# Edge sort in steps of 26 columns, rows marked by one-input operations, sums cleared in parts

## What was changed

A step of the sort takes 26 columns instead of 13, so there are 32 steps of doubled operations. ScalarE scales 13 of the 26 columns (8 of 13 before). The one-hot lanes of the two buffers now lie in two places, one of them in `big`. Each step multiplies two blocks of z instead of one. The list operation and the row operations stand at other places in the step. The rows passed are marked by three operations with one tensor and one scalar per partition, instead of one with two broadcast tensors. The clearing DMA is cut into parts, one behind each store of z rows; ScalarE clears the columns between `clear_at` and `sorting_end`, and VectorE's memset ends at `clear_at`.

```diff
--- before.py
+++ after.py
@@ -81,15 +81,15 @@
     BIAS = 32768
     SLOTS = 24
     RING = (16, 12)
-    BT = 13
+    BT = 26
     BY_BN, XSET = 25, 4
-    Z_AT, ZR = 6, 8
+    Z_AT, ZR, ZS = 3, 8, 2
     MR = 14
     BY_POOL = (0, 3)
     FIRST = 12
     DIGIT = 64
     ROWS_T = TC + 4
-    BY_ACT = 8
+    BY_ACT = 13
     NCH = 7
     PR = 8
     H_ENDS = (9, 18, 27, 36, 43, 47, NB)
@@ -128,9 +128,8 @@
         src_i, dst_i = (arena[:, i * TW:(i + 1) * TW].bitcast(I32) for i in range(2))
         pairs = arena[:, 2 * TW:6 * TW].bitcast(F16).rearrange("p (a t q) -> p a t q", a=4, q=2)
         high, low, lane_of, col_of = (pairs[:, i, :, :] for i in range(4))
-        hot_lane = arena[:, 0:BT * P].bitcast(F16).rearrange("p (r t m) -> p r t m", r=2, t=BT)
         is_col = arena[:, 6 * TW:6 * TW + BT * HI].bitcast(F16).rearrange("p (r t m) -> p r t m", r=2, t=BT)
-        assert BT * P <= 2 * TW and 6 * TW + BT * HI <= SLOTS * W1 + 2 * D
+        assert BT * P // 2 <= 2 * TW and 6 * TW + BT * HI <= SLOTS * W1 + 2 * D
         free = node[:, :, :].rearrange("p b d -> p (b d)")
         taken = 0
@@ -231,9 +230,13 @@
         codes_at = at
         code_f = carve_sort(TW)
         hot_col = carve_sort(BT * 2 * HI).bitcast(F16).rearrange("p (r t a m) -> p r t a m", r=2, t=BT, a=2)
+        clear_at = max(codes_at + 2 * NT, codes_at + TW)
+        hot_lane = [a.bitcast(F16).rearrange("p (t m) -> p t m", t=BT)
+                    for a in (arena[:, 0:BT * P // 2], carve_sort(BT * P // 2))]
         sorting_end = at
+        assert clear_at < sorting_end
         assert codes_at + 2 * NT <= sorting_end
-        assert PR == ZR and 2 * KD * D + ZR * D <= 6 * KD * D and Z_AT + NB < TW // BT
+        assert PR == ZR and 2 * KD * D + ZR * D <= 6 * KD * D and Z_AT + -(-NB // ZS) < TW // BT
         XAT = -(-taken // D)
         x_rows = node[:, XAT:NB, :]
         x_sets = [range(b, min(b + XSET, BY_BN)) for b in range(0, BY_BN, XSET)]
@@ -243,7 +246,7 @@
         x_slot = {b: i % 3 * XSET + j for i, blocks in enumerate(x_sets) for j, b in enumerate(blocks)}
         z_sets = [range(b, min(b + 4, NB)) for b in range(0, NB, 4)]
         x_turned = node[:, :, :].rearrange("p b (k m) -> p b k m", k=KD)
-        starts_two = small[0:NB2, 0:3 * C].bitcast(F16).rearrange("p (j c q) -> p j c q", j=3, q=2)
+        starts_kept = small[0:NB2, 0:3 * C].rearrange("p (j c) -> p j c", j=3)
         jumps = small[0:NB2, 4 * C:10 * C].bitcast(F16).rearrange("p (j c h d) -> p j c h d", j=3, h=2, d=2)
         end_of = small[0:NB2, 10 * C:10 * C + 1]
         ci = big[:, codes_at:codes_at + NT].bitcast(I32)
@@ -379,7 +382,7 @@
         s_strip = sem("row_strip_made")
         s_earlier = sem("chunk_masks_made")
         s_cnt = sem("counts_summed")
-        s_nrow = sem("totals_and_rows_needed_made")
+        s_nrow = sem("totals_rows_and_units_made")
         s_row0 = sem("totals_carried_first_rows_summed")
         s_digit = sem("base_digits_made")
         s_based = [sem(f"base_digits_moved_{i}") for i in range(2)]
@@ -400,7 +403,6 @@
         s_lowp = sem("low_part_copied")
         s_list = sem("chunk_listed")
         s_region = sem("region_constants_made")
-        s_unit = sem("whole_tiles_and_units_made")
         s_unit_sum = sem("region_sums_made")
         s_kept = sem("sums_of_units_kept")
         s_jump = sem("row_jumps_and_ends_made")
@@ -409,6 +411,7 @@
         s_dest = sem("list_rows_made")
         s_scat = [sem(f"rows_scattered_{i}") for i in range(2)]
         s_cleared = sem("sums_cleared_by_dma")
+        s_blank = sem("sums_cleared_by_act")
         s_xt = [sem(f"x_columns_in_{i}") for i in range(2)]
         s_xpad = sem("x_pad_set")
         s_seg = sem("segments_made")
@@ -535,10 +538,18 @@
             e.wait_ge(s_xpad, 1)
             e.dma_start(x_turned[:, NB - 1, :, 0:LAST], x_cols_last).then_inc(s_xt[1], 16)
             e.wait_ge(s_pick, NB)
-            times, over = divmod(NB * W2 - sorting_end, NTR)
-            e.dma_start(acc[:, sorting_end:NB * W2 - over].rearrange("p (n w) -> p n w", w=NTR),
-                        local.unsqueeze(1).to_broadcast([P, times, NTR])).then_inc(s_cleared, 16)
-            e.dma_start(acc[:, NB * W2 - over:NB * W2], local[:, 0:over]).then_inc(s_cleared, 16)
+
+        times, over = divmod(NB * W2 - sorting_end, NTR)
+        clear_cut = [times * i // len(z_sets) for i in range(len(z_sets) + 1)]
+        clear_parts = [i for i in range(len(z_sets)) if clear_cut[i + 1] > clear_cut[i]]
+
+        def sp_clear(e, i):
+            n = clear_cut[i + 1] - clear_cut[i]
+            at_ = sorting_end + clear_cut[i] * NTR
+            e.dma_start(acc[:, at_:at_ + n * NTR].rearrange("p (n w) -> p n w", w=NTR),
+                        local.unsqueeze(1).to_broadcast([P, n, NTR])).then_inc(s_cleared, 16)
+            if i == clear_parts[0]:
+                e.dma_start(acc[:, NB * W2 - over:NB * W2], local[:, 0:over]).then_inc(s_cleared, 16)
         def sp_x_rows(e, i):
             blocks, at_ = x_sets[i], i % 3 * XSET
@@ -665,7 +676,7 @@
             e.wait_ge(s_nrow, 2)
             e.matmul(ps[4][0:NB2, 0:C], below_b[0:NB2, :], small_t[0:NB2, 3, :], start=True, stop=True).then_inc(s_row0, 1)
             pe_centre(e, 1)
-            e.wait_ge(s_unit, 1)
+            e.wait_ge(s_nrow, 3)
             e.matmul(ps[5][0:NB2, 2:4], below_b[0:NB2, :], block_t[0:NB2, 0:2], start=True, stop=True).then_inc(s_unit_sum, 1)
             e.matmul(ps[5][0:NB2, 4:6], ones[0:NB2, 0:NB2], block_t[0:NB2, 0:2], start=True, stop=True).then_inc(s_unit_sum, 1)
             e.wait_ge(s_earlier, 7)
@@ -688,20 +699,20 @@
             for k in range(TW // BT):
                 c, t = divmod(k, TH // BT)
                 r = k % 2
+                if t == 1 and c < C:
+                    pe_rows(e, c)
                 e.wait_ge(s_hlane, k + 1)
                 e.wait_ge(s_hcola, BY_ACT * (k + 1))
                 e.wait_ge(s_hcold, 2 * (k + 1))
                 if c >= 2 and t == 0:
                     e.wait_ge(s_list, c - 1)
                 for u in range(BT):
-                    m = e.matmul(ps[4 + c % 2][:, 0:2 * HI], hot_lane[:, r, u, :],
+                    m = e.matmul(ps[4 + c % 2][:, 0:2 * HI], hot_lane[r][:, u, :],
                                  hot_col[:, r, u, :, :].rearrange("p a m -> p (a m)"),
                                  start=(t == 0 and u == 0), stop=(t == TH // BT - 1 and u == BT - 1))
                 m.then_inc(s_sorted, 1)
-                if t == 1 and c < C:
-                    pe_rows(e, c)
-                if Z_AT <= k < Z_AT + NB:
-                    pe_z(e, k - Z_AT)
+                for b in z_at(k - Z_AT):
+                    pe_z(e, b)
             e.wait_ge(s_z, NB)
             for i in range(2):
                 for j in range(TJ):
@@ -714,6 +725,10 @@
                     if i and j in (0, TJ - 1):
                         m.then_inc(s_listT, 1)
+        def z_at(i):
+
+            return range(ZS * i, min(ZS * i + ZS, NB)) if i >= 0 else range(0)
+
         def pe_centre(e, k):
             if k == 0:
                 e.wait_ge(s_wg, 48)
@@ -737,7 +752,7 @@
             m.then_inc(s_zP, 1)
         def pe_rows(e, c):
-            e.wait_ge(s_passed, c + 1)
+            e.wait_ge(s_passed, 3 * (c + 1))
             if c:
                 e.wait_ge(s_dest, c)
             for g in range(GG):
@@ -777,14 +792,23 @@
                 e.wait_ge(s_iscol, k + 1)
                 if k >= 2:
                     e.wait_ge(s_sorted, k - 1)
+                made_before = z_at(k - Z_AT - 1)
                 for u in range(BY_ACT):
                     e.activation(hot_col[:, r, u, 0, :], is_col[:, r, u, :], ACT.Copy,
                                  scale=code_f[:, t0 + u:t0 + u + 1]).then_inc(s_hcola, 1)
-                if t == 1 and c:
+                    if u == BY_ACT // 2:
+                        for b in made_before[0:1]:
+                            act_z(e, b)
+                if t == 0 and c:
                     act_low(e, c - 1)
-                if 0 < k - Z_AT <= NB:
-                    act_z(e, k - Z_AT - 1)
+                for b in made_before[1:]:
+                    act_z(e, b)
             act_low(e, CC - 1)
+            blank = sorting_end - clear_at
+            for a in range(0, blank, 4 * P):
+                n = min(4 * P, blank - a)
+                e.activation(acc[:, clear_at + a:clear_at + a + n],
+                             ones[:, 0:1].to_broadcast([P, n]), ACT.Copy, scale=0.0).then_inc(s_blank, 1)
         def act_stats(e, i):
             blocks = x_sets[i]
@@ -960,21 +984,21 @@
                     e.wait_ge(s_hcold, 2 * (k - 1))
                 e.tensor_tensor(paired(is_col[:, r, :, :]), counted(BT, HI), across(col_of, t0, BT, HI),
                                 ALU.is_equal).then_inc(s_iscol, 1)
+                if t == 1 and c:
+                    dve_list(e, c - 1)
                 if k >= 2:
```

(28 more changed lines are left out.)

## The computation

```python
x = x + gnn(layernorm(x), edge_index=(src, dst))   # x: 6250 x 256, 106250 edges
x = x + moe(layernorm(x))                          # 6 experts, the best 2

def gnn(X, edge_index, W_root, W_neigh, b):
    row, col = edge_index
    denom = max(segment_sum(1, row), 1)
    neigh_mean = segment_sum(X[col], row) / denom
    H = relu(X @ W_root + neigh_mean @ W_neigh + b)
    gg = segment_sum(abs(H[row] - H[col]) ** 2, row) / denom
    return tanh(gg)
```

## The kernel as it stood

| what | before |
|---|---|
| time, median of 3 (lowest to highest) | 3369.09 us (3353.32 to 3370.18) |
| profiled execution: its time, its span | 3366.67 us, 3364.9 us |
| PE, VectorE, ScalarE, GpSimd busy in the span | 73%, 59%, 25%, 60% |
| the two passes, on the chain that ended last (PE L1276, DVE L1317) | 35%, 13% |
| edge sort, scatters and lists up to the first pass | about 110 to 311 us of the span |
| VectorE and GpSimd busy in 190 to 230 us | 39.93 us, 34.82 us |
| granted TensorE clock, mean | 0.799 |

### One profiled run, no edit

The page is one execution under the profiler, slowest core; times in us unless marked ns, Lnnn a source line. Parts: engine busy times, 40 slices in busy tenths (PEclk is TensorE's granted clock), DMA queues, the critical chain, the costliest instruction groups (busy, mean ns, idle before and its releaser), DMA issues.

```text
span 3364.9 us, 32393 instructions
## 1 busy us (share of the span) xinstructions
PE 2467.6 (73%) x8893; PEld 1401.9 (42%) x8893; DVE 1996.8 (59%) x5195; ACT 857.9 (25%) x2400; POOL 2017.0 (60%) x2054
## 2 busy tenths in 40 slices
PE   7584666666566666663887887887887887898887
PEld 4463343334333333341333332332333333688776
DVE  8995444445444444446666666666666667665444
ACT  8792000000000000004222222222222223454343
POOL 3487666666666666656665666666666663223554
PEclk7696676767777776766888888888888888899989
DMA  3633333333333333325333233332332334333433
GB/s 109 196 61 66 91 92 91 93 90 92 91 91 92 90 94 90 94 83 188 89 90 89 87 92 90 89 94 85 89 91 86 90 92 136 98 115 98 132 114 120
DMA packets 171846, 332.87 MB, mean 99 GB/s; under 512 B 42752, under 2 KB 107756, under 8 KB 171410
## 3 DMA queue, kind: packets, MB, share of 16 engines
q0 software_dynamic: 99792, 247.98, 26.1%
q1 hardware_dynamic: 71874, 82.82, 7.5%
HBM read 280.07 MB, written 41.35 MB: 96 GB/s over the span
## 4 chain that ended last, share of the span: by engine, by line
PE 46%; DVE 20%; issue 13%; another core or an unknown queue 10%; DVEq 6%; DMA 2%; ACT 1%; POOL 1%; SPq 0%; ACTq 0%; POOLq 0%
PE ps L1276 35%; DVE big L1317 13%; PE ps L2150 6%; DVEq L1286 6%; PE ps L2125 3%; DVE graph L1311 2%; PE ps L1327 1%; DVE big L969 1%; DVE arena L961 1%; PE ps L2093 1%; DMA xn_table<-late 1%; PE ps L2173 0%; DVE big L841 0%; DMA big<-node 0%
## 5 line engine op out<-in xcount | busy, mean ns | idle before, releaser
L1276 PE MATMUL ps<-arena,graph 128*128 128x258 f32 (+3 forms) x3956 | 1752.4, 605 | 699.5 <-issue 343.1
L1317 DVE TENSOR_TENSOR big<-ps,big 128x258 f32 (+1 forms) x1978 | 1102.9, 558 | 786.6 <-remote 370.5
L1276 PEld LDWEIGHTS ps<-arena,graph 128*128 128x128 f32 (+1 forms) x3956 | 805.3, 228 | 1633.9 <-issue 853.5
L1242 POOL DMA_INDIRECT arena<-h_table,graph x842 | 796.9, 946 | 450.1 <-PE ps L1276 176.3
L1242 POOL DMA_INDIRECT arena<-xn_table,graph x842 | 796.8, 946 | 416.9 <-PE ps L1276 169.9
L1311 DVE TENSOR_SCALAR graph<-iota,graph 128x128 f32<-128x128 f32 x1684 | 499.7, 297 | 293.4 <-issue 209.5
L1255 ACT ACTIVATE arena<-arena 128x256 f32<-128x256 f32 x842 | 348.3, 416 | 885.7 <-DMA arena<-h_table,graph 823.3
L1373 ACT ACTIVATE node<-late 128x256 f32<-128x256 f32 x49 | 19.6, 412 | 1204.6 <-DVE late L1357 1204.0
L1680 POOL DMA_INDIRECT arena<-xn_table,node x109 | 115.5, 1060 | 249.9 <-PE ps L2093 159.2
L635 POOL DMA_INDIRECT edge_list<-big x64 | 136.3, 2130 | 45.3 <-issue 45.0
L1745 DVE TENSOR_TENSOR big<-ps,node 128x256 f32<-128x256 f32 x109 | 46.1, 423 | 175.7 <-PE ps L2125 117.6
(11 more groups left out here) (330 smaller groups left out, 1658.8 us busy)
## 6 DMA issues: line engine op xcount, KB each, us to landing
y_table<-big SPq DMA_DIRECT2D x53, 256.0 KB
arena<-xn_table,graph POOLq DMA_INDIRECT x842
arena<-h_table,graph POOLq DMA_INDIRECT x842
big<-graph SPq DMA_DIRECT2D x1, 8480.0 KB, 47.2
xn_table<-late SPq DMA_DIRECT2D x12, 512.0 KB
late<-h_table SPq DMA_DIRECT2D x12, 512.0 KB
xn_table<-big SPq DMA_DIRECT2D x12, 512.0 KB
result<-big SPq DMA_DIRECT2D x12, 512.0 KB
```

What stands on the lines that cost most here:

```text
L1242: e.indirect_dma_start(out=row, out_offset=None, in_=table, in_offset=bass.IndirectOffsetOnAxis(ap=idx[:, t:t + 1], axis=0)).then_inc(s_ro ...
L1276: e.matmul(out_, hot[part, g % HOTS, :], moving, start=True, stop=True).then_inc(s_sum[i], 1)
L1317: e.tensor_tensor(block, ps[a % BANKS][:, 0:width], block, ALU.add)._wait_ge(s_sum[i], a + 1).then_inc(s_add[i], 1)
```

## Expected

The prediction took GpSimd's queue of 64 scatters, not the sort, to set the end where the change acts. 3369 us less 13 for the scatters and 1 after the memset's 0.7 us gave 3355 us, range 3332 to 3388.

## Measured

Run time stayed within half a per cent, up by 0.4%.

| | before | after |
|---|---|---|
| time, median (lowest to highest) | 3363.01 us (3353.32 to 3372.44) | 3377.59 us (3367.06 to 3386.42) |
| ratio of after to before, 95% interval | | 1.004 (1.0031 to 1.005) |
| last list operation of the sort ends | 275.6 us | 269.1 us |
| last scatter is issued | 290.3 us | 301.2 us |
| first one-hot operation of the first pass | 313.5 us | 323.6 us |

The kernel became 0.4% slower, about 14.6 us. In the traces the sort ends 6.5 us earlier and the scatters, which need its lists, end 10.9 us later. Of these 10.9 us, 10.1 are still there when the first pass begins. The rest of the 16.9 us between the two profiled spans (3364.9 and 3381.8 us) came up at the end, in the expert tiles, where no work was changed; one trace each does not tell it from the run-to-run spread.

The account below looks back on a forecast made before the run.

Parts of the forecast that it names:

- The scatters, not the sort, set the end: Sort stage: GpSimd's queue of 64 scatters bounds it; VectorE's last list operation is over some 15 us before the last scatter.
- The sort ends about 20 us earlier: Sort on VectorE: halved step count, new marking and clear in parts together end it about 20 us earlier.
- 5 us from fewer operations: VectorE in the sort: half as many operations, each nearly proportional in time to its elements, save about 5 us in all.
- 3 us from the marking: VectorE in the sort: marking the passed rows the new way saves perhaps 3 us.
- The clear in parts removes a 7.5 us stall: ScalarE in the sort: it waited 7.5 us for a z store behind the 8480 KB clear; cutting the clear removes this.
- I take 2.2 us a scatter: GpSimd from 130 us: 64 scatters end near 273 us instead of 290, 17 us less, of which 13 are counted.
- counter-forecast: Scatters tied to VectorE's 4.2 us steps: about 30 out at sort end, near 3395 us; slower by over 0.5% given 0.18.
- The memset before the first pass shrinks by 0.7 us: VectorE's memset on the path, 6.57 us for 7814 columns, shrinks to about 7000 columns, 0.7 us less.

## Review

### Why the prediction missed: the pace of the scatters was held by VectorE

The main cause: GpSimd's scatters set the end of this stage, and VectorE's unbroken row of long operations held single scatters up. The first took 8.24 us instead of 3.01 us, and five more took 7.24 us each where an unhindered one takes 1.54 us, one per chunk between 152 and 198 us; in the kernel before, the longest took 5.42 us. All 64 together took 150.3 us instead of 136.3 us. In the same 73 us, 19 scatters went out instead of 25, and the last ended at 301.2 us instead of 290.3 us. With a one-element operation and a wait for it put twice into each of the first 16 steps, and all else as changed, no scatter took over 2.83 us, the last ended at 283.3 us (285.2 us with a tiny operation that reads two tensors), and the kernel took 0.9974 (0.9957 to 0.999) and 0.995 (0.9932 to 0.9969) of the kernel before, where the change alone took 1.004 (1.0031 to 1.005).

Point by point:

- **The scatters, not the sort, set the end.** Right. The sort ended 6.5 us earlier and the kernel became slower.
- **The sort ends about 20 us earlier.** Wrong in size: 6.5 us. The gains named (5 us from fewer operations, 3 us from the marking, 7.5 us from the stall) come to 15.5 us and not to 20. From one list operation to the next VectorE took 9.98 us before and 9.75 us after while rows were marked, and 8.8 to 9.2 us before and 9.38 us after in the later chunks. There the list operation, now one comparison behind its chunk, waits 0.78 us for ScalarE. The vanished stall, some 7 us in the intervals of the lists, is about the whole gain.
- **The clear in parts removes a 7.5 us stall.** The stall vanished, but not by the parts: with one clearing DMA put back it did not come back, and the kernel took 1.0029 (1.001 to 1.0047) of the kernel before, whose interval overlaps that of the change. That clear was 6784 KB instead of 8480 KB. Which of the other parts removes the stall was not tried.
- **"I take 2.2 us a scatter" from 130 us on, the last near 273 us.** This is the step that failed: the last ended at 301.2 us. From 131.7 to 204.2 us the changed kernel issued one scatter per 4.03 us (18 in 72.5 us), the one before one per 3.00 us (24 in 72.0 us, from 132.9 to 204.8 us). Over the rest it was 2.1 us in both. The long scatters of before (5.4 us) stood in the trace; I took them to belong to the old marking operation and to vanish with it. With that one operation put back into the changed kernel the long ones were 7.24 us all the same (ratio 1.0033), so it was not their cause.
- **The counter-forecast: if GpSimd gets through only once per VectorE step of 4.2 us, 30 scatters are out when the sort ends and the kernel takes about 3395 us.** It named the coupling to VectorE and the right sign, but not the mechanism or the size: 47 scatters were out when the sort ended, and in the later chunks four went out in two steps (9.38 us). What counts is the order of VectorE's operations. With only the two small operations that make a chunk's row numbers moved to another place, the long scatters fell from 7.24 to 4.27 us, the last ended at 289.3 us, and the kernel took 0.9987 (0.9972 to 1.0002).
- **The memset before the first pass shrinks by 0.7 us.** Right: 6.57 to 5.89 us.

The Trainium skill bears on this under "Who interferes with whom" of "SBUF — State Buffer": VectorE and GpSimd share one pair of SBUF ports as an exclusive lock, and an operation of VectorE with two SBUF inputs contends with a GpSimd instruction that reads SBUF. The sort's comparisons and multiplications read two tensors from SBUF and the scatter reads its rows and row numbers from there, so the held scatters agree with it. The page has the lock held for one instruction. In the later chunks the trace agrees: a scatter of 2.49 us got through as the comparison that it met ended. Earlier it differs: a scatter waited from 152.14 us to about 157.84 us, past the ends of six operations of at most 1.88 us, until VectorE came to the row operation, which has one input in SBUF and one in PSUM. The measurement decides here.

Left open: why a scatter that starts inside a comparison is let in at the next change of operation in some places (2.49 us in the later chunks) and passes over several changes in others. An input in PSUM is not needed, since a tiny addition of two SBUF columns ended the holding too. A pause is not needed either: in the kernel before, the long ones got through as the list operation began (188.72 us), with no pause there. The kernels with tiny operations do not separate the operation itself, the wait behind it, and the shift in time that both bring: where one of them ended a holding, the scatter got through as the tiny operation began (about 155.44 us), 0.2 us ahead of the pause. A tiny operation without the wait was not tried. The repeated long ones of before and after began about 0.1 us ahead of a change (at 184.84 and 152.14 us), those of the kernel with the row operations moved did not (158.63 us, the next change at 159.97 us), and in the changed kernel one that began just as close ahead of a change of operation (at 264.49 us) took only 1.63 us. So this alone does not explain it. Also open is what steps of 13 columns are worth by themselves: put back with the list operation at its new place, they made VectorE wait 2.73 us per chunk for the list's sums, and the kernel took 1.0078 (1.0061 to 1.0094).

### What to carry to other kernels

Where indirect DMAs issued by GpSimd set the pace beside a busy VectorE, look at the longest of them and at what VectorE does at the moment when each gets through, not at the mean. If it is held by an unbroken row of long operations, a one-element operation with a wait for it at regular places in VectorE's order can be worth more than the work it costs: here the sort ended 4 us later and the scatters 18 us earlier than in the changed kernel without it. When steps are made larger, check again where the small operations and waits fall.

### What the runs showed of the hardware

A one-element operation of VectorE (0.06 or 0.15 us) with a wait for it (0.03 to 0.05 us), before and after each lane comparison, kept every scatter under 2.83 us, whether that operation read no tensor or two from SBUF. Without them, five scatters that take 1.54 us alone were held 5.7 us more, while others, without any pause of VectorE, got through at the next change of operation.

The scatter in its turn seems to slow VectorE a little: the three marking operations took 0.87 us in all with no scatter beside them (at 128.88 us), and 1.08 to 1.23 us in the six later chunks with scatters beside them (1.23 us at 148.26 us). It is not so everywhere: in the kernel with the row operations moved they took 0.87 us (at 156.31 us) although a scatter began in their middle (156.67 us).
